# Graph attention on one core: the search stretches gathered by GpSimd alone, and the scores of a pair of octets in two halves

## The edit

GpSimd gathers the stretches of every group from the fifth on with one indirect DMA each, in turn into three buffers (0, 1, 0, 2), by four columns of row numbers. VectorE counts the rows of every group in the same way; the cast to one column and the transpose of odd groups are gone, and so is SyncE's loop. The scores of a pair of octets, 64 matmuls in the program, are no longer formed all behind the turn of the second octet: the half of the first octet comes before that turn, with the wait for the softmax of the pair before (`p_norm`) ahead of it, and the half of the second octet stays behind it.

```diff
-AT_EVEN_ROWS = -16
-AT_ODD_ROWS = -16
+AT_ROWS = -16
...
-        win_row = sb("win_row", [P, 2])
-        win_idx = sb("win_idx", [P, 2], I32)
+        win_row = sb("win_row", [P, 4])
+        win_idx = sb("win_idx", [P, 4], I32)
...
-            def odd_rows(b, count):
-
-                wait_apart(sp, odd_turned_ready, count, sp_passed)
-                for q in range(QUADS):
-                    _, at = nc.values_load_multi_w_load_instructions(
-                        odd_turned[DEG * q:DEG * q + 1, b, :], engines=(mybir.EngineType.SP,), min_val=0,
-                        max_val=SAMPLES - 1, skip_runtime_bounds_check_because="a count of the samples, less one")
-                    for j in range(DEG):
-                        sp.dma_start(windows[DEG * q + j:DEG * q + j + 1, 1 + b, 0:2 * WIN],
-                                     win_table[bass.ds(at[j], 1), :]).then_inc(odd_in[b][q], 16)
-
-            sp.wait_ge(table_in, 64)
-            with sp.Fori(0, (ITS - 6) // 4) as pair:
-                odd_rows(0, pair * 2 + 1)
-                odd_rows(1, pair * 2 + 2)
-            odd_rows(0, ITS // 2 - 2)
...
-            def gather_windows(even, at):
-                wait_apart(pool, win_idx_ready, even - 1, pool_passed)
+            def gather_windows(u, buffer, at):
+                wait_apart(pool, win_idx_ready, u - (DIRECT - 1), pool_passed)
                 pool.indirect_dma_start(
-                    out=windows[:, 0, 0:2 * WIN], out_offset=None, in_=win_table,
-                    in_offset=bass.IndirectOffsetOnAxis(ap=win_idx[:, at:at + 1], axis=0)).then_inc(win_in[0], 16)
+                    out=windows[:, buffer, 0:2 * WIN], out_offset=None, in_=win_table,
+                    in_offset=bass.IndirectOffsetOnAxis(ap=win_idx[:, at:at + 1], axis=0)).then_inc(win_in[buffer], 16)
...
-                if s.has_even(AT_STRETCH) and (s.looped or s.at >= 16 + AT_STRETCH):
+                if s.has_iteration(AT_STRETCH) and (s.looped or s.at >= 16 + AT_STRETCH):
                     wait_apart(pool, idx_ready, s.iteration(AT_STRETCH) - 1, pool_passed)
                     if not s.looped and s.at == 16 + AT_STRETCH:
                         pool.wait_ge(table_in, 64)
-                    gather_windows(s.round(AT_STRETCH), s.slot(AT_STRETCH, PERIOD) // RING)
+                    at = s.slot(AT_STRETCH, PERIOD) // OCTS_PER_IT
+                    gather_windows(s.iteration(AT_STRETCH), (0, 1, 0, 2)[at], at)
...
+                if s.has_batch(L_SCORES):
+                    wait(pe, p_norm, s.batch(L_SCORES))
+                    wait(pe, q_sb, s.octet(L_SCORES - 1))
+                    wait_apart(pe, h_sb, s.octet(L_SCORES - 1), pe_passed)
+                    scores_of(s, 0)
                 if s.has(0):
...
                 if s.has_batch(L_SCORES):
-                    wait(pe, p_norm, s.batch(L_SCORES))
                     wait(pe, q_sb, s.octet(L_SCORES - 2))
                     wait_apart(pe, h_sb, s.octet(L_SCORES - 2), pe_passed)
...
-                    for par in range(2):
-                        for p in range(PAIRS):
...
-                    mm.then_inc(s_ps, 1)
+                    scores_of(s, 1).then_inc(s_ps, 1)
+
+            def scores_of(s, par):
+
+                for p in range(PAIRS):
+                    for q in range(QUADS):
+                        for h in range(2):
+                            lo = p * P + DEG * q
+                            hi = D * h
+                            mm = pe.matmul(
+                                ps[DEG * q:DEG * q + DEG, B_S + h,
+                                   (PAIRS * par + p) * DEG:(PAIRS * par + p + 1) * DEG],
+                                qT[hi:hi + D, s.slot(L_SCORES - par, 4), lo:lo + DEG],
+                                hT[hi:hi + D, s.slot(L_SCORES - par, RING), lo:lo + DEG],
+                                start=True, stop=True)
+                return mm
...
-            def even_rows_of(u, half, at):
-
-                count_rows(u, at, half + 3)
+            def rows_of(u, at):
+
+                count_rows(u, at, u + 1)
                 V.tensor_scalar(win_idx[:, at:at + 1], win_row[:, at:at + 1], -1.0, None, ALU.add).then_inc(win_idx_ready, 1)
-
-            def odd_rows_of(u, b, count):
-
-                V.tensor_scalar(flags[0][:, :], samples[:, :], node_f[:, bass.ds(u, 1)], None, ALU.is_lt, ALU.add,
-                                accum_out=odd_row[:, :]).then_inc(odd_row_ok, 1)
-                dve.wait_ge(odd_row_ok, count)
-                V.tensor_scalar(odd_idx[:, :], odd_row[:, :], -1.0, None, ALU.add).then_inc(odd_idx_ok, 1)
-                wait_apart(dve, odd_idx_ok, count, dve_passed)
-                V.transpose(odd_turned[:, b, :], odd_idx[:, :].broadcast_to((P, DEG))).then_inc(odd_turned_ready, 1)
...
             def odd_landed(b, times):
-                for q in range(QUADS):
-                    dve.wait_ge(odd_in[b][q], times * (16 * DEG))
+                dve.wait_ge(win_in[1 + b], times * 16 + 32)
```

More of the change, by code:

```diff
@@ L106, in has_batch @@
         return (self.at - lag) % 2 == 0 and (self.looped or 0 <= self.at - lag < self.octets)
-    def has_even(self, lag):
-        return self.has_iteration(lag) and (self.at - lag) // 4 % 2 == 0
     def has_odd(self, lag):
@@ L263, in gnn_kernel @@
         windows = sb("windows", [P, 3, 2 * WIN + DEG], I32)
-        odd_row = sb("odd_row", [P, 1])
-        odd_idx = sb("odd_idx", [P, 1], I32)
-        odd_turned = sb("odd_turned", [P, 2, DEG], I32)
         below = sb("below", [P, 1])
@@ L321, in gnn_kernel @@
         win_in = [sem(f"win_in{i}") for i in range(3)]
[L322 to L325, removed]
         found = sem("found")
@@ L391, in gnn_kernel @@
         pe_passed, pool_passed, dve_passed = sem("pe_passed"), sem("pool_passed"), sem("dve_passed")
-        sp_passed = sem("sp_passed")
         block = ctx.enter_context(nc.Block())
@@ L1196, in step @@
                             dve.wait_ge(g_in[s.slot(lag, RING)], s.round(lag) * (16 * OCT) + 16 * OCT)
-                    if s.has_even(AT_SEARCH):
+                    if not s.has_odd(AT_SEARCH):
                         even_landed(s.round(AT_SEARCH))
@@ L1206, in step @@
                         search(u, 1, 1 + b, s.slot(AT_SEARCH, PERIOD) // OCTS_PER_IT)
[L1207 to L1210, removed]
+                if s.has_iteration(AT_ROWS) and (s.looped or s.at >= 4 * DIRECT + AT_ROWS):
+                    rows_of(s.iteration(AT_ROWS), s.slot(AT_ROWS, PERIOD) // OCTS_PER_IT)
             def to_diagonal(s, pr, first, last):
```

## The program it belongs to

```python
# x (12500, 64), src and dst (400000,), dst sorted ascending; D = 64, DEG = 32
h = x @ w_lin + b_lin
msg = h[edge_src]                                   # a row for each edge
dense, mask = ...                                   # per node its first 32 messages, and which exist
def _mab(x, y, in_w, ..., y_mask):
    q, k, v = ...                                   # three 64x64 products
    s = einsum('bqd,bkd->bqk', q, k) / sqrt(d)      # masked with y_mask
    h = softmax(s) @ v @ out_w + out_b + x
    return h + relu(h @ ff_w + ff_b)
xb = _mab(dense, dense, enc..., mask)               # 32x32 scores for each node
xp = relu(xb @ pma_lin_w + pma_lin_b)
p  = _mab(seed, xp, pma..., mask)                   # one row per node
dd = _mab(p, p, dec...)
out = layernorm(x + relu(nan_to_num(dd)))
```

## Where the time went without the edit

| | us |
|---|---|
| median of 3 runs (lowest, highest) | 5931.16 (5931.1, 5932.51) |
| the profiled execution, its own time | 5922.08 |
| the profiled execution, its span | 5920.2 |
| TensorE matmuls, busy | 3754.6 (63%) |
| VectorE, busy | 3080.2 (52%) |
| GpSimd, busy | 3014.8 (51%) |
| ScalarE, busy | 1185.0 (20%) |
| granted TensorE clock, mean | 0.768 |

### One profiled run, no edit

One profiled execution on the slowest core, in us unless ns is written; L12 is line 12 of the kernel. 1 busy time (PEld: TensorE's weight loads), 2 busy tenths in 40 slices (PEclk: granted clock), 3 DMA queues, 4 the chain that ended last, 5 costly groups with the idle time before them and its releaser, 6 DMA issues.

```text
span 5920.2 us, 129856 instructions
## 1 busy us (share of the span) xinstructions
PE 3754.6 (63%) x43268; PEld 2342.1 (40%) x43268; DVE 3080.2 (52%) x7134; ACT 1185.0 (20%) x2208; POOL 3014.8 (51%) x3189
## 2 busy tenths in 40 slices
PE   3566666666666666666666666666666666666666
PEld 2333343443334344433343433343434333434343
DVE  3455555555555555555555554555555555555565
ACT  1111221212112112121121221211212112112222
POOL 4455555555555555555455545554555555555551
PEclk6777777777777777777777777777777777777778
DMA  4222222222222222222222222222222222222220
GB/s 163 56 62 59 62 61 62 59 59 64 60 60 62 61 61 60 60 63 59 59 62 61 63 58 60 64 60 58 63 61 62 59 59 65 60 59 62 64 78 21
DMA packets 179221, 371.68 MB, mean 63 GB/s; under 512 B 61453, under 2 KB 114357, under 8 KB 178501
## 3 DMA queue, kind: packets, MB, share of 16 engines
q0 software_dynamic: 154272, 325.79, 20.5%
q1 hardware_dynamic: 23909, 36.73, 2.0%
q10 hardware_dynamic: 320, 0.10, 0.0%
HBM read 349.58 MB, written 16.32 MB: 62 GB/s over the span
## 4 chain that ended last, share of the span: by engine, by line
PE 42%; issue 28%; another core or an unknown queue 17%; DVE 9%; ACT 2%; DVEq 0%; POOL 0%; ACTq 0%; DMA 0%; SPq 0%; POOLq 0%
PE ps L717 7%; PE ps L769 6%; PE ps L666 5%; PE ps L678 5%; PE ps L710 5%; PE ps L751 4%; PE ps L702 3%; PE ps L724 3%; PE ps L782 2%; DVE xb L1125 2%; DVE top L1132 1%; DVE h L1064 1%; DVE flags L942 1%; ACT xp L844 1%
## 5 line engine op out<-in xcount | busy, mean ns | idle before, releaser
L574 POOL DMA_INDIRECT gathered<-node_table,idx x3125 | 2961.7, 948 | 2706.8 <-PE ps L678 1305.5
L1064 DVE SCALAR_TENSOR_TENSOR h<-ps,cols,hT 128x512 f32<-128x512 f32 x391 | 293.5, 751 | 1721.9 <-PE ps L678 1327.8
L717 PE MATMUL ps<-h,ff_diag 128*128 128x512 f32 x782 | 564.0, 811 | 327.2 <-DVE h L1064 315.2
L769 PE MATMUL ps<-hT,qT 64*32 64x32 f32 x25088 | 369.8, 222 | 527.0 <-issue 486.0
L702 PE MATMUL ps<-ident,xp 128*128 128x128 f32 x1564 | 323.3, 343 | 540.7 <-ACT xp L844 500.9
L678 PE MATMUL ps<-probs_diag,gathered 128*64 128x128 f32 x6256 | 552.9, 331 | 108.4 <-issue 104.9
L666 PE MATMUL ps<-ident,gathered 128*128 128x128 f32 x3128 | 590.1, 347 | 23.1 <-DMA gathered<-node_table,idx 17.8
L666 PEld LDWEIGHTS ps<-ident,gathered 128*128 128x128 f32 x3128 | 485.9, 208 | 237.0 <-issue 224.5
L769 PEld LDWEIGHTS ps<-hT,qT 64*32 64x32 f32 x25088 | 297.8, 121 | 696.6 <-issue 690.7
L1215 DVE STREAM_TRANSPOSE probs_diag<-probs 32x512 f32<-32x512 f32 x784 | 549.0, 700 | 18.3
L836 ACT ACTIVATE qT<-ps,cols 128x512 f32<-128x512 f32 x391 | 267.8, 685 | 1429.7 <-PE ps L666 832.7
(11 more groups left out here) (197 smaller groups left out, 3317.5 us busy)
## 6 DMA issues: line engine op xcount, KB each, us to landing
windows<-win_table SPq DMA_DIRECT2D x6016, 2.8 KB
gathered<-node_table,idx POOLq DMA_INDIRECT x3125
node_table<-gathered SPq DMA_DIRECT2D x24, 384.0 KB, 2.6
out_rows<-rows SPq DMA_DIRECT2D x5, 416.0 KB
win_table<-in_dst SPq DMA_DIRECT2D x1, 1716.0 KB
win_table<-in_src SPq DMA_DIRECT2D x1, 1716.0 KB
rows<-in_x SPq DMA_DIRECT2D x2, 640.0 KB, 5.2
rows<-in_x SPq DMA_DIRECT2D x1, 768.0 KB, 7.2
```

The costliest lines, as they stand in the source:

```text
L574: pool.indirect_dma_start(out=gathered[:, s.slot(0, RING), t * ROW:(t + 1) * ROW], out_offset=None, in_=table, in_offset=bass.IndirectOffs ...
L717: pe.matmul(ps[:, B_FF, :], ff_diag[:, :], h2[:, s.slot(L_FF, 2), :], start=True, stop=True).then_inc(ff_ps, 1)
L769: mm = pe.matmul(ps[DEG * q:DEG * q + DEG, B_S + h, (PAIRS * par + p) * DEG:(PAIRS * par + p + 1) * DEG], qT[hi:hi + D, s.slot(L_SCORES - ...
```

## Forecast, written ahead of the run

TensorE was taken to set the pace, mostly by waiting, busy 63% of the span. From 5931 us, 20 us for VectorE's shorter work and 45 us for the split scores came off: 5866, say 5865 us; range 5640 to 5970 us.

## On the chip

Run time went up by 6.7%.

The changed kernel takes 6326.02 us (median of 8 runs, 6309.45 to 6332.58), the kernel before 5930.83 us (8 runs): a ratio of 1.0666, 95% interval 1.0652 to 1.0679, so 395 us slower. The profiled execution spans 6330.9 us.

A forecast was written before the change was run, and what follows sets the result against it.

The forecast's parts named there:

- code or descriptors that come late: Guess for TensorE's 486 us standstill at the score matmuls and VectorE's 394 us before the residual; not shown by the trace.
- The step that failed: Splitting the scores breaks up a burst where TensorE starves: a twentieth of 880 us of standstills, 45 us, gained.
- The softmax: The scores' first half needs the softmax, ready at 3027.2 us; TensorE gets there at 3028.1 us: no new wait.
- GpSimd's further gathers and SyncE's loop: GpSimd's 47 further gathers should be free; SyncE's 6016 row copies go; VectorE's shorter work in odd groups gains 20 us.
- The strongest way to the other side: Split delays the second octet's turn, ScalarE's copies and next residual: 0.5 us for each of 196 pairs, about 6010 us.

## Looking back

### Why the prediction was wrong

Forecast were 5865 us, 5640 to 5970 us, and a chance of 0.64 for faster; measured were 6326 us, 6.7% slower than before. The main cause is the split of the scores. With nothing else changed it costs 436 us (6384 against 5948 us, +7.3%); the gathers moved to GpSimd, with the scores left whole, win 194 us (5754 against 5948 us, -3.3%); together they lose 395 us. Beside the moved gathers the split is dearer still: 6326 us less 0.9674 times 5931 us is 588 us, 3.0 us for each of 196 pairs of octets. A lower clock is not the cause: the granted clock fell from 0.768 to 0.711, but outside the scores TensorE was busy 107 us less than before.

**What bounds the kernel.** The prediction saw that TensorE mostly waits, that it stands 486 us at the score matmuls, most of it inside bursts where no wait is written, and that VectorE stands 394 us before the residual. It guessed at code or descriptors that come late, said that the trace does not show it, and did not ask what the other engines did in those microseconds. GpSimd's gathers answer it. In the kernel before, every score burst that met an octet's gather in flight took over 2 us (96 bursts, median 6.9), and of the 100 that met none 98 took less (median 1.3). With the split in place and two of eight gathers left, TensorE's matmuls as they were, idle time inside the scores went from 858 to 13 us, and VectorE's waits of that kind from 499 to at most 1.2 us. The Trainium skill (Runtime: NRT & Kernel Launch, "Instruction fetch mechanics") holds that the cost of going from one block of code to the next is mostly hidden; these runs agree, with 387 code packets both in the kernel of 6326 us and in that of 4253 us.

**The step that failed.** Of the split the prediction said: "It breaks up a burst in which TensorE starves, but the starving may only move", with 45 us counted as gained and 0.5 us a pair as the worst case. The starving did not shrink: it moved into both pairs of a group where it had been in one, and nearly doubled. Before, the pair of octets that ends a group formed its scores behind the landing of the gathers (some 1.8 us after the last issue), in some 1.4 us. Its turn (the transposes of the newest octet) and diagonal product, 20 instructions that take 3 to 4 us, began while the last gathers were under way, without standing still. In the kernel before (its last issue ends at 3005.89 us):

```profile
3006.05 1.98 PE L666 MATMUL ps<-ident,gathered 128*128 128x128 f32 x8
...
3007.82 1.91 PE L751 MATMUL ps<-xb,pma_diag 128*128 128x512 f32 x2
...
3009.66 1.42 PE L769 MATMUL ps<-hT,qT 64*32 64x32 f32 x128
```

The split put 128 instructions ahead of them. In a flight, from an octet's first gather to the landing, TensorE gets some 95 instructions away (the median over the crawling bursts of either kernel, 80% within 93 to 101; about 106 with the moved gathers alone) and then crawls, mostly one to six passes every 0.7 to 1.4 us, until the landing. So the turn and the product now wait for the landing too. In the other pair, whose scores crawled already, they were pushed behind the crawl as well. Idle time inside the scores rose from 486 to 858 us, idle and busy time of the score group from 897 to 1541 us.

**Neither the place nor the time of the added work.** With the scores whole, 64 small matmul passes more ahead of the turn made 6377 us, two large matmuls (four passes) with the longer busy time 5799 us, on a chip where the kernel before took 5865 us. So neither the place ahead of the turn nor the time taken there is the price. The count of instructions is the reading that fits the 95; as the added matmuls differ in shape too, it is not shown by itself.

**The softmax.** That the first half brings no new wait for the softmax ("so no new wait") was right: of the idle time inside the scores after the change only 16 us were put down to the softmax.

**GpSimd's further gathers and SyncE's loop.** The direction was right, the size was not: 20 us forecast, 194 us measured for this part alone. The prediction priced VectorE's two operations and gave SyncE's 6016 copies, which go as well, no price. Where the rest comes from was read and not tested: TensorE's wait for ScalarE's `xp`, 501 us before, is 72 us with this part alone, while its wait for the residual grew from 315 to 616 us. Whether SyncE's instructions, the copies' traffic or VectorE's shorter work did it stays open.

**The strongest way to the other side** was named rightly, the split ahead of the turn, and sized at 0.5 us a pair where 2.2 to 3.0 us were measured.

My own theory failed once too. With GpSimd held back until the scores were through, idle time inside the scores fell from 858 to 74 us as expected, yet the kernel took 7020 us (+18%): the gathers of two octets then ran back to back, and TensorE's wait for the residual rose to 1144 us and that for `xp` to 840 us. Keeping the scores clear of the flight is not enough; other work that waits for a signal of TensorE pays for it too.

### What to carry to other kernels

Where an engine stands still inside a run of instructions that has no wait, look at what the other engines and the DMA queues do in the same microseconds before naming a cause; sorting all such bursts by whether a gather was in flight pointed to the cause here in the trace alone, and a run with fewer gathers confirmed it. Beside indirect gathers like these, try giving TensorE work of few and long instructions, with the bursts of small matmuls behind the landing. When two edits come together, time them apart: here one won 3.3% and the other lost 7.3%.

### What the runs showed of the hardware

- While GpSimd's indirect gathers of 128 rows of 768 bytes were in flight, TensorE issued about 95 weight loads and matmul passes and then crawled, mostly one to six passes every 0.7 to 1.4 us, until about 1.8 us after the end of the last issue (median 1.78 us in the kernel before). What in the chip is shared is not shown, nor whether the recording of the profile has a part in it.
- In a flight TensorE's signals came late too, by the reading of the "remote" waits: the attention's 6.06 us behind its recorded end, 1.81 us behind the last issue. With a quarter of the gathers these waits of the residual fell from 499 to at most 1.2 us.
- With a quarter of the gathers the kernel took 4253 us and the mean granted clock rose from 0.711 to 0.870 of full speed: TensorE stood still less and was granted 2.4 GHz, not 1.2 GHz, for more of the time.
